# A new order of the interleaved steps of an attention, attention and mixture-of-experts kernel

### Which function is being tuned?

```python
x = layernorm(x + attention_A(x))              # 16 heads of 8, RoPE, no mask, fp32
y = x + attention_B(layernorm(x) * ln1)        # 16 heads of 8, causal
y = y + moe(layernorm(y) * ln2)                # all 8 experts, the top 2 weighted
x = layernorm(y)

# attention: softmax(q k^T / sqrt(8)) v, then the projection
# moe: h = gelu(x w1[e]);  y_all[e] = h w2[e];  sum over the 2 chosen of gate * y_all
```

### What does the change do?

Only the text of `ORDER` changes: the same steps stand in another order. The cut of it shows the start, the passage from stage A to B, the passage from B to M, and the end. The gelu steps (`M up`) stand behind `B exp 3 7` in both. Fillers 0 to 8 stand in stages A and B; fillers 9, 10 and 11, which stood in B and M, now stand behind `M down 3 3`.

```diff
@@ -42,42 +42,43 @@
 ORDER = """
-A in 0 | W vals 0 | W busy 0 | W load 0 | A pack 0 | W load 1 | W split 0 | A pack 1 | W split 1 | A split 0
-W vals 1 | W wide 0 | W busy 1 | A split 1 | A xpb 0 | A qk 0 0 | A in 1 | A qk 0 1 | A in 2 | A qk 1 0 | A qk 1 1
-A v 0 | W split 2 | A in 3 | W bias 0 | A max 0 0 | A max 0 1 | A max 0 2 | A v 1 | A max 0 3 | A max 0 4 | A max 0 5
-A max 0 6 | A max 0 7 | A xpb 1 | A max 1 0 | A qk 2 0 | A qk 2 1 | W load 2 | W busy 2 | A mt 0 0 | A max 1 1
-W busy 3 | A mt 0 1 | W vals 2 | A max 1 2 | A max 1 3 | W busy 4 | W load 3 | W busy 5 | A exp 0 0 | A max 1 4
-A exp 0 1 | A max 1 5 | A v 2 | A exp 0 2 | A max 1 6 | A qk 3 0 | A exp 0 3 | A exp 0 4 | W load 4 | A max 1 7
...
-B pack 0 | A ot 1 | B qk 0 | A proj 1 | A pv 2 0 | A z 1 | A exp 2 6 | A exp 2 7 | A pv 2 1 | A pv 2 2 | A mt 3 0
-A pv 2 3 | B max 0 0 | B pack 1 | B v 0 | B max 0 1 | B max 0 2 | B in 1 | A exp 3 0 | B max 0 3 | W load 8 | A ut 2
-A exp 3 1 | B max 0 4 | B qk 1 | A exp 3 2 | B max 0 5 | A pv 3 0 | A exp 3 3 | B max 0 6 | A ot 2 | B max 0 7
-A exp 3 4 | A pv 3 1 | B mt 0 0 | W load 9 | A exp 3 5 | B max 1 0 | A xpb 3 | B max 1 1 | A exp 3 6 | B max 1 2
-B max 1 3 | B exp 0 0 | A proj 2 | A exp 3 7 | B pack 2 | A pv 3 2 | B exp 0 1 | B max 1 4 | B max 1 5 | A pv 3 3
...
-B exp 3 3 | B z 0 | B ut 2 | B exp 3 4 | B proj 1 | B exp 3 5 | M in 0 | B pv 3 0 | B exp 3 6 | B exp 3 7 | B pv 3 1
-M logits 0 | M up 0 0 | M up 0 1 | M rank 0 | M route 0 | M tanh 0 | B z 1 | M up 0 2 | B pv 3 2 | M turn 0 | B pv 3 3
-M gate 0 0 | M gate 0 1 | M in 1 | W busy 11 | M cut 0 0 | M gate 0 2 | B ut 3 | M cut 0 1 | M cut 0 2 | M up 0 3
...
-B proj 3 | M in 2 | M up 1 2 | M up 1 3 | M gate 1 2 | M gate 1 3 | M down 1 0 | M rank 2 | M route 2 | M logits 2
-M cut 1 2 | M up 2 0 | M down 1 1 | M tanh 2 | B z 3 | M up 2 1 | M down 1 2 | M turn 2 | M in 3 | M gate 2 0
-M gate 2 1 | M cut 2 0 | M cut 2 1 | M down 1 3 | M proj 0 | M up 2 2 | M up 2 3 | M logits 3 | M gate 2 2 | M cut 2 2
-M gate 2 3 | M up 3 0 | M up 3 1 | M down 2 0 | M down 2 1 | M rank 3 | M tanh 3 | M route 3 | M proj 1 | M down 2 2
-M turn 3 | M gate 3 0 | M gate 3 1 | M gate 3 2 | M end 0 | M cut 3 0 | M end 1 | M cut 3 1 | M down 2 3 | M up 3 2
-M up 3 3 | M down 3 0 | M gate 3 3 | M proj 2 | M down 3 1 | M down 3 2 | M down 3 3 | M end 2 | M proj 3 | M end 3
+A in 0 | W vals 0 | W load 0 | W busy 0 | W split 0 | W split 1 | A qk 0 0 | A qk 0 1 | A in 1 | W wide 0 | W busy 1
+W busy 2 | W busy 3 | A pack 0 | W split 2 | A in 2 | A in 3 | W load 1 | W bias 0 | W busy 4 | W load 2 | W load 3
+A qk 1 0 | A qk 1 1 | A pack 1 | A max 0 0 | A max 0 1 | A v 0 | W busy 5 | A split 0 | A split 1 | A max 0 2
+W vals 1 | A max 0 3 | A max 0 4 | A max 0 5 | A qk 2 0 | A max 0 6 | A mt 0 0 | A qk 2 1 | A xpb 0 | W busy 6
+A exp 0 0 | A max 0 7 | A exp 0 1 | A v 1 | A max 1 0 | A max 1 1 | A exp 0 2 | A mt 0 1 | A pv 0 0 | A max 1 2
+A exp 0 3 | A max 1 3 | A max 1 4 | A exp 0 4 | A pv 0 1 | A max 1 5 | W vals 2 | W load 4 | A exp 0 5 | A max 1 6
...
+A max 3 3 | B in 0 | A exp 2 2 | A ut 1 | A exp 2 3 | A max 3 4 | B qk 0 | A exp 2 4 | A max 3 5 | A pv 2 0
+A exp 2 5 | A max 3 6 | A ot 1 | W load 7 | A pv 2 1 | A exp 2 6 | A max 3 7 | A exp 2 7 | W load 8 | A proj 1
+B max 0 0 | A mt 3 0 | A pv 2 2 | B max 0 1 | A pv 2 3 | A z 1 | A exp 3 0 | B max 0 2 | A exp 3 1 | A ut 2 | B in 1
+A exp 3 2 | B max 0 3 | B max 0 4 | A ot 2 | B qk 1 | A proj 2 | A exp 3 3 | A pv 3 0 | A exp 3 4 | B max 0 5
+A pv 3 1 | A exp 3 5 | B max 0 6 | A exp 3 6 | B max 0 7 | A exp 3 7 | B max 1 0 | B max 1 1 | B pack 1 | A z 2
...
+B proj 1 | M logits 0 | B pv 2 3 | B exp 3 3 | B exp 3 4 | M rank 0 | B exp 3 5 | B pv 3 0 | B ut 2 | M tanh 0
+B exp 3 6 | B exp 3 7 | B pv 3 1 | B z 1 | M route 0 | M up 0 0 | B pv 3 2 | M turn 0 | B pv 3 3 | M in 1 | M up 0 1
+B ot 2 | M gate 0 0 | M gate 0 1 | B ut 3 | M logits 1 | M cut 0 0 | M rank 1 | M gate 0 2 | M up 0 2 | M cut 0 1
+B proj 2 | M up 0 3 | M route 1 | B z 2 | M tanh 1 | M cut 0 2 | B ot 3 | M up 1 0 | M down 0 0 | M down 0 1
...
+M up 2 3 | M cut 2 2 | M turn 3 | M gate 2 2 | M gate 2 3 | M down 2 0 | M up 3 0 | M down 2 1 | M up 3 1 | M gate 3 0
+M gate 3 1 | M gate 3 2 | M cut 3 0 | M gate 3 3 | M down 2 2 | M cut 3 1 | M up 3 2 | M down 2 3 | M proj 1
+M down 3 0 | M up 3 3 | M down 3 1 | M down 3 2 | M proj 2 | M end 1 | M down 3 3 | W busy 9 | M proj 3 | M end 2
+W busy 10 | M end 3 | W busy 11
 """
```

More of the change, by code:

```diff
@@ L55 @@
-A pv 1 1 | A split 3 | A exp 1 7 | W vals 3 | A exp 2 0 | A proj 0 | W load 7 | A max 3 4 | A exp 2 1 | A pv 1 2
-A exp 2 2 | A pv 1 3 | A exp 2 3 | A exp 2 4 | A z 0 | A max 3 5 | A ut 1 | B in 0 | A exp 2 5 | A max 3 6 | A max 3 7
-B pack 0 | A ot 1 | B qk 0 | A proj 1 | A pv 2 0 | A z 1 | A exp 2 6 | A exp 2 7 | A pv 2 1 | A pv 2 2 | A mt 3 0
-A pv 2 3 | B max 0 0 | B pack 1 | B v 0 | B max 0 1 | B max 0 2 | B in 1 | A exp 3 0 | B max 0 3 | W load 8 | A ut 2
-A exp 3 1 | B max 0 4 | B qk 1 | A exp 3 2 | B max 0 5 | A pv 3 0 | A exp 3 3 | B max 0 6 | A ot 2 | B max 0 7
@@ L60 @@
-A exp 3 4 | A pv 3 1 | B mt 0 0 | W load 9 | A exp 3 5 | B max 1 0 | A xpb 3 | B max 1 1 | A exp 3 6 | B max 1 2
-B max 1 3 | B exp 0 0 | A proj 2 | A exp 3 7 | B pack 2 | A pv 3 2 | B exp 0 1 | B max 1 4 | B max 1 5 | A pv 3 3
-B exp 0 2 | B exp 0 3 | A z 2 | B max 1 6 | B in 2 | B pv 0 0 | B exp 0 4 | B exp 0 5 | B max 1 7 | B qk 2 | B pv 0 1
-B mt 1 0 | B exp 0 6 | B exp 0 7 | A ut 3 | W busy 7 | B v 1 | B v 2 | A ot 3 | B pv 0 2 | B pv 0 3 | B exp 1 0
-B exp 1 1 | B max 2 0 | B exp 1 2 | B max 2 1 | B exp 1 3 | B max 2 2 | B exp 1 4 | B exp 1 5 | B pack 3 | A proj 3
@@ L65 @@
[L65 to L69, removed]
@@ L70 @@
-B exp 3 3 | B z 0 | B ut 2 | B exp 3 4 | B proj 1 | B exp 3 5 | M in 0 | B pv 3 0 | B exp 3 6 | B exp 3 7 | B pv 3 1
-M logits 0 | M up 0 0 | M up 0 1 | M rank 0 | M route 0 | M tanh 0 | B z 1 | M up 0 2 | B pv 3 2 | M turn 0 | B pv 3 3
-M gate 0 0 | M gate 0 1 | M in 1 | W busy 11 | M cut 0 0 | M gate 0 2 | B ut 3 | M cut 0 1 | M cut 0 2 | M up 0 3
-B ot 2 | M up 1 0 | M logits 1 | M tanh 1 | M gate 0 3 | M rank 1 | M route 1 | M down 0 0 | M up 1 1 | M down 0 1
-B proj 2 | M down 0 2 | M turn 1 | B ot 3 | M cut 1 0 | M gate 1 0 | B z 2 | M gate 1 1 | M cut 1 1 | M down 0 3
@@ new lines @@
+A exp 0 0 | A max 0 7 | A exp 0 1 | A v 1 | A max 1 0 | A max 1 1 | A exp 0 2 | A mt 0 1 | A pv 0 0 | A max 1 2
+A exp 0 3 | A max 1 3 | A max 1 4 | A exp 0 4 | A pv 0 1 | A max 1 5 | W vals 2 | W load 4 | A exp 0 5 | A max 1 6
+W busy 7 | A exp 0 6 | A max 1 7 | A qk 3 0 | A exp 0 7 | A xpb 1 | A max 2 0 | A pack 2 | A split 2 | A qk 3 1
+A mt 1 0 | A pv 0 2 | A v 2 | A max 2 1 | A pv 0 3 | A max 2 2 | W vals 3 | A pack 3 | A exp 1 0 | A exp 1 1 | A ut 0
+A max 2 3 | A v 3 | A exp 1 2 | A max 2 4 | A pv 1 0 | W load 5 | A max 2 5 | A exp 1 3 | A split 3 | A ot 0
@@ new lines @@
+A max 2 6 | A exp 1 4 | A max 2 7 | A proj 0 | A exp 1 5 | A pv 1 1 | A mt 2 0 | A exp 1 6 | A max 3 0 | W load 6
+A exp 1 7 | A pv 1 2 | A xpb 2 | A max 3 1 | A z 0 | A exp 2 0 | B pack 0 | A max 3 2 | A pv 1 3 | A exp 2 1
+A max 3 3 | B in 0 | A exp 2 2 | A ut 1 | A exp 2 3 | A max 3 4 | B qk 0 | A exp 2 4 | A max 3 5 | A pv 2 0
+A exp 2 5 | A max 3 6 | A ot 1 | W load 7 | A pv 2 1 | A exp 2 6 | A max 3 7 | A exp 2 7 | W load 8 | A proj 1
+B max 0 0 | A mt 3 0 | A pv 2 2 | B max 0 1 | A pv 2 3 | A z 1 | A exp 3 0 | B max 0 2 | A exp 3 1 | A ut 2 | B in 1
@@ new lines @@
+A exp 3 2 | B max 0 3 | B max 0 4 | A ot 2 | B qk 1 | A proj 2 | A exp 3 3 | A pv 3 0 | A exp 3 4 | B max 0 5
+A pv 3 1 | A exp 3 5 | B max 0 6 | A exp 3 6 | B max 0 7 | A exp 3 7 | B max 1 0 | B max 1 1 | B pack 1 | A z 2
+A xpb 3 | W load 9 | B max 1 2 | B mt 0 0 | A pv 3 2 | A pv 3 3 | B max 1 3 | B in 2 | A ut 3 | B exp 0 0 | B exp 0 1
+B max 1 4 | B qk 2 | A ot 3 | B exp 0 2 | B max 1 5 | B exp 0 3 | A proj 3 | B v 0 | B exp 0 4 | B exp 0 5 | B pack 2
+B max 1 6 | B max 1 7 | W busy 8 | A z 3 | B pv 0 0 | B max 2 0 | W split 3 | B exp 0 6 | B exp 0 7 | B pv 0 1
@@ new lines @@
+B in 3 | B v 1 | B v 2 | B mt 1 0 | B pv 0 2 | B max 2 1 | B pv 0 3 | B max 2 2 | B max 2 3 | B ut 0 | W split 4
+B qk 3 | B v 3 | B exp 1 0 | B pack 3 | B exp 1 1 | B max 2 4 | B exp 1 2 | B max 2 5 | B exp 1 3 | B max 2 6
+B exp 1 4 | B max 2 7 | B ot 0 | B exp 1 5 | B max 3 0 | B proj 0 | B mt 2 0 | B pv 1 0 | B exp 1 6 | B max 3 1
+B pv 1 1 | B exp 1 7 | B max 3 2 | B exp 2 0 | B max 3 3 | B pv 1 2 | B exp 2 1 | B max 3 4 | B exp 2 2 | B pv 1 3
+B z 0 | B mt 3 0 | B max 3 5 | B exp 2 3 | B max 3 6 | B ut 1 | B exp 2 4 | B exp 2 5 | B pv 2 0 | B exp 2 6
@@ new lines @@
+B max 3 7 | B ot 1 | B exp 2 7 | B pv 2 1 | M in 0 | B mt 3 1 | B exp 3 0 | B exp 3 1 | B pv 2 2 | B exp 3 2
+B proj 1 | M logits 0 | B pv 2 3 | B exp 3 3 | B exp 3 4 | M rank 0 | B exp 3 5 | B pv 3 0 | B ut 2 | M tanh 0
+B exp 3 6 | B exp 3 7 | B pv 3 1 | B z 1 | M route 0 | M up 0 0 | B pv 3 2 | M turn 0 | B pv 3 3 | M in 1 | M up 0 1
```

(7 more changed lines are left out.)

### What does the profiler show before the change?

The page is one execution under the profiler, slowest core; times in us unless marked ns, Lnnn a source line. Parts: engine busy times, 40 slices in busy tenths (PEclk is TensorE's granted clock), DMA queues, the critical chain, the costliest instruction groups (busy, mean ns, idle before and its releaser), DMA issues.

```text
span 191.7 us, 4646 instructions; the slowest of 8 cores (187.5 to 191.7 us)
## 1 busy us (share of the span) xinstructions
PE 170.0 (89%) x1857; PEld 107.5 (56%) x1857; DVE 152.7 (80%) x291; ACT 113.5 (59%) x182; POOL 92.0 (48%) x119
## 2 busy tenths in 40 slices
PE   8764699798998699999999989999999999998980
PEld 5551355443444354445646544566887887886860
DVE  7699999799989477797388999764868897986753
ACT  3230016668796535968784896998745755855400
POOL 6069526280050600037479278891571970953611
PEclk9997579999999957999999999999999999999998
DMA  5632305216200200520200200000000000000020
GB/s 128 153 99 56 110 1 134 65 56 140 57 5 0 87 0 0 142 55 3 84 3 0 89 2 4 1 3 0 3 0 0 5 0 3 0 0 2 18 68 27
DMA packets 12080, 7.69 MB, mean 40 GB/s; under 512 B 1929, under 2 KB 11914, under 8 KB 12058
## 3 DMA queue, kind: packets, MB, share of 16 engines
q1 hardware_dynamic: 11770, 7.06, 13.6%
q10 hardware_dynamic: 288, 0.33, 0.8%
HBM read 3.65 MB, written 0.52 MB: 22 GB/s over the span
## 4 chain that ended last, share of the span: by engine, by line
PE 51%; DVE 27%; ACT 10%; issue 7%; DMA 3%; POOLq 0%; POOL 0%; ACTq 0%; DVEq 0%
PE psum L582 13%; DVE mx L865 12%; PE psum L702 10%; PE psum L686 5%; ACT pt L543 5%; PE psum L660 5%; PE psum L656 4%; DMA pt<-in_w_a 3%; DVE hid L921 3%; PE psum L726 2%; DVE rot L847 2%; PE psum L711 2%; PE psum L773 2%; PE psum L587 2%; PE psum L755 2%
## 5 line engine op out<-in xcount | busy, mean ns | idle before, releaser
L543 ACT ACTIVATE pt<-psum 128x1024 f32<-128x1024 f32 (+1 forms) x64 | 55.8, 917 | 12.7 <-PE psum L686 12.6
L865 DVE TENSOR_REDUCE mx<-psum 128x4 bf16<-128x1024 f32 x32 | 37.1, 1218 | 2.3 <-PE psum L656 2.2
L868 DVE TENSOR_REDUCE mx<-psum 128x6 bf16<-128x768 f32 x32 | 29.4, 954 | 8.8 <-PE psum L660 8.6
L656 PE MATMUL psum<-qk 31*128 31x256 f16 (+1 forms) x256 | 23.3, 277 | 8.8 <-DVE mx L865 2.4
L484 POOL TENSOR_TENSOR cuts<-hid,cuts 128x1024 f16<-128x1024 f32 x11 | 23.3, 2134 | 16.0 <-ACT cuts L568 16.0
L463 POOL TENSOR_SCALAR_AFFINE_SELECT pt<-pt 128x512 f32<-128x512 f32 x32 | 20.2, 642 | 21.7 <-ACT pt L543 21.1
L702 PE MATMUL psum<-pt,v 128*32 128x256 f32 (+1 forms) x512 | 30.1, 358 | 0.1
L469 POOL TENSOR_TENSOR rstd<-ve,halfc 128x2 f32<-128x2 f32 (+1 forms) x12 | 9.8, 816 | 34.4 <-DVE ve L888 20.0
L921 DVE TENSOR_TENSOR hid<-hid,psum 128x1024 f32<-128x1024 f32 x16 | 19.0, 1216 | 6.0 <-ACT hid L559 3.8
L582 PE MATMUL psum<-xs,w1s 128*128 128x256 f16 x192 | 22.6, 273 | 0.0
L686 PE MATMUL psum<-qk 32*128 32x256 f16 (+1 forms) x256 | 19.6, 263 | 1.2 <-DVE mx L865 0.7
(11 more groups left out here) (115 smaller groups left out, 261.8 us busy)
## 6 DMA issues: line engine op xcount, KB each, us to landing
qk<-qs SPq DMA_DIRECT2D x24, 128.0 KB, 2.2
hid<-in_w SPq DMA_DIRECT2D x8, 128.0 KB, 2.7
w2s<-in_w SPq DMA_DIRECT2D x8, 128.0 KB, 2.8
xin<-in_x SPq DMA_DIRECT2D x4, 128.0 KB, 5.0
out<-z SPq DMA_DIRECT2D x4, 128.0 KB, 1.8
ropes<-in_rope SPq DMA_DIRECT2D x1, 256.0 KB, 4.6
pt<-in_w_a ACTq DMA_DIRECT2D x1, 192.0 KB, 5.8
pt<-in_w_b SPq DMA_DIRECT2D x1, 192.0 KB, 3.5
```

The lines of the kernel that those rows point to most:

```text
L543: act.activation(pt[pt_at[at] % PT_SLOTS][:, :, 0:n], src, ACT.Exp, scale=SCALE).then_inc(a_free, 1)
L656: last = pe.matmul(ps[:, to:to + keys], qk[u][g:g + DATA, q, 0, qt * P:(qt + 1) * P], qk[u][g:g + DATA, q, 1, 0:keys], start=s == "A" or q ...
L865: dve.tensor_reduce(mx[u][:, 1:3, heads], ps[:, :].rearrange("p (h t n) -> p t h n", t=TILES, h=2), AX.X, ALU.max).then_inc(d_free, 1)
L868: dve.tensor_reduce(mx[u][:, :, heads], blocks, AX.X, ALU.max).then_inc(d_free, 1)
```

### How fast was the old version?

| what | value |
|---|---|
| time, median of 3 runs | 190.87 us (190.67 to 190.92) |
| span of the profiled execution, slowest core | 191.7 us |
| spans of the 8 cores in it | 187.5 to 191.7 us |
| TensorE (PE) busy | 170.0 us, 89% |
| VectorE (DVE) busy | 152.7 us, 80% |
| ScalarE (ACT) busy | 113.5 us, 59% |
| GpSimd (POOL) busy | 92.0 us, 48% |
| chain that ended last | PE 51%, DVE 27%, ACT 10%, issue 7%, DMA 3% |
| largest lines in that chain | PE L582 13%, DVE L865 12%, PE L702 10% |

### What was expected?

From about 60 us TensorE was taken to bound the kernel, by its standstills and its clock. The sum was 190.9 - 3.0 - 2.0 + 0.5 + 0.1 (filler 9) = 186.5 us, range 183.0 to 190.8.

### Did it help?

Run time went up by 4.3%.

The kernel with the new order takes 199.95 us (198.31 to 202.04, 4 runs) where the old one takes 190.89 us (190.67 to 191.66). The ratio is 1.0434, with a 95% interval of 1.0373 to 1.0495: it is slower by 4.3%, where 186.5 us was forecast. Ratios and intervals leave out executions that ran in a slower state of the chip, which the medians keep, so the two can differ a little, and the interval of the new order with four pieces is wide because few were left (its five times lie between 187.3 and 191.3 us).

What follows compares the result with a forecast made beforehand.

Steps and rivals of the forecast that it cites:

- The hole of TensorE ahead of stage B's first max closes: From 65 to 67 us, ahead of B max 0 0, TensorE's hole and the lower-clock stretch go, gaining 3.0 us together.
- Three fillers leave the busy part: Fillers 9 to 11 leave TensorE's busy stretch in B and M for the end, gaining 2.0 us together.
- At the end 0.5 us is lost: Late in M, VectorE's added gate and proj steps fit beside the last down pairs, with 0.5 us lost.
- The order of M, but for its end: In stage M before its end, the forecast's sum had no term, so no gain or loss was counted.
- The strongest way to the other side: With three fillers fewer in B and M, another hole opens and the clock falls there: 192 us; chance of slower 0.17.

### Why was the prediction wrong?

**The main cause.** Stage M (the experts) runs a subtraction of 128x1024 elements on GpSimd, 2.1 us, for each `cut` step. In the new order, small VectorE operations of M that have two inputs in SBUF, or are a cast or a scaling from SBUF to SBUF (in rank, route and z), stand at the moment when it runs. Each waits until that operation ends: 0.29 us becomes up to 2.25 us, 0.17 us up to 2.10 us. That makes VectorE busy for 6.9 us more (152.7 to 159.6 us) on a chain for which TensorE waits, which opens holes in TensorE's work in M (7.3 us in all instead of 1.0, 7.2 of them waits for VectorE) and lowers its mean granted clock there from 1.00 to 0.90; M grows from 52.1 to 65.8 us, of which some 2 us is work that the old order had done earlier. Shown by the same new order with that one subtraction made in four pieces: 190.07 us against about 200 (ratio to the old kernel 0.983, 0.946 to 1.019, against 1.043), VectorE busy for 153.2 us, M 54.3 us, no fall of the clock there. A control speaks for the meeting of the two as what costs: with the same four pieces the old order became slower (195.56 us against 192.91 for the old kernel), not faster. So the new order loses 4.3% to the old one with the subtraction whole, and is ahead of it, 190.07 us against 195.56, with the subtraction in four pieces.

The Trainium skill, page "SBUF — State Buffer", section "Who interferes with whom", says that VectorE and GpSimd share a pair of SBUF ports under an exclusive lock, and that whoever comes first holds it for the whole instruction while the other is fully blocked. The traces agree: the held operations end within 0.15 us of GpSimd's (VectorE's at 133.07, 135.42 and 142.15 us, GpSimd's at 132.92, 135.38 and 142.07). It also says that a VectorE instruction with at most one SBUF input, outside the two-port modes, doesn't contend. The traces agree here too: the multiplication with one operand in PSUM isn't held (1.218 against 1.216 us), nor is a reduction inside the subtraction (0.29 us).

**Step by step.**

- *The hole of TensorE ahead of stage B's first max closes, and its stretch at the lower clock with it: 3.0 us.* Half right. That hole closed, but another opened at 75 us, behind the next transfer of q and k and shorter: TensorE stands still for 1.0 us instead of 1.5, and the half-speed stretch lasts about 4 us instead of some 7.
- *Three fillers leave the busy part: 2.0 us.* Not measured by itself. Together with the step above, 5.0 us were forecast for the new order of the attention stages A and B and the fillers' move; with that order and the old order of M the kernel was 1.6% faster (interval 1.0 to 2.1%), 3.0 us. The sign was right and the size too large.
- *At the end 0.5 us is lost.* Nearly nothing was: both kernels end 6.1 us after the last down eviction starts.
- *The order of M, but for its end, is put at nothing.* This is the step that failed. The sum had no term for the middle of stage M, some 50 us in which TensorE was busy for 51.1 of 52.1 us and so seemed to be the only thing that mattered, and no price for a VectorE operation that another engine makes longer. With the old order of A and B and the new order of M the kernel was 6.4% slower (1.0635). From the end of attention to the last down step the work is the same but for two up steps more and one filler less; what changed is which engine's work stands beside which.
- *The strongest way to the other side: a new hole and a fall of the clock in B or M, 192 us.* That kind of event did happen, at 137 to 151 us and more weakly at 170 to 178, but the price was far too small, and its reason wasn't the lack of fillers. The kernel with the new order of A and B and the old order of M has none of the three fillers in B or M either, and its mean granted clock in M is 1.00. With fillers put into the two holes that open the first fall the traced core's clock stayed full there, yet the kernel still took 198.55 us.

The old trace held the warning. Its `ahead` rows have a median of 288 ns for an operation and 1011 ns as its maximum, and 2134 ns for its sister, each time beside a GpSimd subtraction (`ahead` is the tile of the expert ranks, 128x128 on VectorE). An operation whose maximum is seven times its minimum isn't priced by its mean, and a new order deals these cases anew.

### What carries over to other kernels?

When the order of steps changes, check beside the dependencies which long GpSimd operations on SBUF will run while VectorE has short SBUF-only work on a chain that another engine waits for: look for rows whose maximum is far over the median, and for a VectorE busy total that grows with no work added. A long GpSimd operation can be made in pieces, but pieces cost (about 2.6 us for four quarters instead of 2.1 us for the whole), so it pays only where VectorE's chain is the one waited for, and pieces too large bring little.

### What did the runs show of the hardware?

- The lengthening isn't in proportion to the operation's size: one of 128x16 elements was held for 1.9 us (0.17 to 2.10 us) just as one of 128x128 was. What counts is how long GpSimd's instruction still runs.
- Halving the instruction halved the longest wait (2253 to 1284 ns) but took only 1.1 us off VectorE's busy total, quartering it took off 6.4 us. With quarters one short operation got through between two pieces, and the next met the next piece (0.28 us, then 0.65 us instead of 0.29).
- That isn't certain. In the old order with quarters an operation of 128x16 elements was held for 2.4 us, through four pieces on end, on six of the 8 cores. No run here shows when VectorE gets in between two pieces and when it doesn't.
- Filler products put where TensorE stood still kept the traced core's granted clock at 1.00 from 130 to 160 us, where it had been 0.50 from 143 to 151 us without them; over the same 30 us the mean rose from 0.83 to 1.00 on three cores and to 0.94 on five. At 0.50 an up step of twelve products took 2.77 us, at 1.00 it took 1.47.
